# A deformable-convolution tokenizer with its sampling maps built pixels-on-partitions instead of transposed

## What was changed

The stem's pixels are cut into four chunks of 126 (six image rows each, 63 in the last). Positions are made as [32, 100] (taps and coordinates on partitions), flattened by two small transfers into one-partition rows, and spread to all 128 partitions by GpSimd's partition broadcast. With pixels on partitions, ScalarE makes |p - pixel| with a bias per partition, and VectorE min(d, 1) - 1 and the product of the two coordinates, straight into `wmapT`, in halves of two images (800 columns). The map transposes and their evictions are gone. Front work (stem, offsets, positions) now runs two tiles ahead and maps one tile ahead; the loops over tiles are unrolled. The shift of the second batch norm is row 96 of `wdcn`. The weights are quantised by VectorE (scale, clip) and ScalarE (round) between tiles; constants of the batch norms are repeated in memory, one row for each partition, and the first ones are loaded on ScalarE's queue.

```diff
-PK = 111
+ROWS = 6
+PK = ROWS * G1
+LASTK = PIX - (NK - 1) * PK
 # SyncE
+            def spread_positions(t):
+                sp.wait_ge(pxy_ready, t + 1)
+                if t > 0:
+                    sp.wait_ge(pall_ready, 2 * t)
+                for xy in range(2):
+                    sp.dma_start(view(prow[xy], [[TP, TAPS], [1, TP]]),
+                                 pxy[TAPS * xy:TAPS * (xy + 1), :]).then_inc(row_in, 16)
+            for t in range(NT):
+                if t + 2 < NT:
                     sp.wait_ge(stem_ready, IPT * t + IPT)
+                    load_x(sp, t + 2, t % 2)
+                spread_positions(t)
 # GpSimd
-            pool.wait_ge(S["quant_dve"], 4)
...
+            def broadcast_positions(t):
+                pool.wait_ge(row_in, 32 * t + 32)
+                if t >= 2:
+                    pool.wait_ge(absy_ready, MAPS * (t - 1))
+                for n, xy in enumerate((1, 0)):
+                    g.partition_broadcast(pall[t % 2][:, xy, :, :, :],
+                                          view(prow[xy], [[POS, IPT], [TP, TAPS], [1, POS]])).then_inc(pall_ready, 1)
+                    pool.wait_ge(pall_ready, 2 * t + n + 1)
 # TensorE
-                    if nxt and k < TAPS - 2:
-                        turn_map(n, k + 2)
-                mm(dcn_ps, notcls[:], shift2[:], start=False, stop=True).then_inc(dcn_ready, 1)
+                    n = C1 + 1 if k == 0 else C1
+                    m = mm(dcn_ps, view(samp[:n, k, 0, 0:1], [[1, TT]]), wdcn[:n, k, :], start=(k == 0), stop=(k == TAPS - 1))
+            def front_and_back(t):          # f = t + 2
+                sample(t, 0, 0, NK); turn_stem(f, 0); turn_stem(f, 1)
+                sample(t, 1, 0, NK); turn_stem(f, 2); turn_stem(f, 3)
+                sample(t, 2, 0, 2);  offsets(f)
+                sample(t, 2, 2, NK); sum_offsets(f)
+                sample(t, 3, 0, NK); stem(f + 1, 0)
+                dcn(t);              stem(f + 1, 1)
 # ScalarE, in place of the copies of the transposed maps
+                nc.scalar.activation(tentx[:, b, :, :], pall[t % 2][:PK, 1, b, :, :], ACT.Abs,
+                                     bias=pixneg[:, 0:1]).then_inc(absx_ready, 1)
+                nc.scalar.activation(wmapT[t % 2][:n, k, b, :, :], pall[t % 2][:n, 0, b, :, :], ACT.Abs,
+                                     bias=pixneg[:n, 1 + k:2 + k]).then_inc(absy_ready, 1)
 # VectorE
-                v.tensor_tensor(view(wmap[k % 4][:], [[G1, G1], [1, G1]]),
-                                view(tent[:, k, :], [[1, G1], [0, G1]]),
-                                view(tent[:, TAPS + k, :], [[0, G1], [1, G1]]), ALU.mult).then_inc(wmap_ready, 1)
+            def tent_x(t, q):               # tent_y the same, on wmapT
+                dve.wait_ge(absx_ready, 2 * t + q + 1)
+                b = tentx[:, HALF * q:HALF * q + HALF, :, :]
+                v.tensor_scalar(b, b, 1.0, 1.0, ALU.min, ALU.subtract).then_inc(tentx_ready, 1)
+            def weights_out(t, q, k):
+                v.tensor_tensor(w, w, tentx[:n, b, :, :], ALU.mult).then_inc(map_ready, 1)
+            def map_and_back(t):            # f, m = t + 2, t + 1
+                leaky(f, 2); leaky(f, 3); tokens(t - 1)
+                tent_x(m, 0); tent_y(m, 0, 0); weights_out(m, 0, 0); tent_y(m, 0, 1); weights_out(m, 0, 1)
+                sampled(t, 0)
+                tent_y(m, 0, 2); weights_out(m, 0, 2); tent_y(m, 0, 3); weights_out(m, 0, 3)
+                sampled(t, 1)
+                tent_x(m, 1); tent_y(m, 1, 0); weights_out(m, 1, 0)
+                sampled(t, 2); positions(f)
+                tent_y(m, 1, 1); weights_out(m, 1, 1); tent_y(m, 1, 2)
+                sampled(t, 3)
+                weights_out(m, 1, 2); leaky(f + 1, 0); leaky(f + 1, 1); tent_y(m, 1, 3); weights_out(m, 1, 3)
...
 # host
+    arr["bn1"] = np.tile(np.stack([n["L0_tok_bn1_" + s] for s in "gbmv"])[None], (64 + 49, 1, 1))
+    arr["bn2"] = np.tile(np.stack([n["L0_tok_bn2_" + s] for s in "gbmv"] + [n["L0_tok_dcn_b"]])[None], (C1 + 1, 1, 1))
```

More of the change, by code:

```diff
@@ L226, in build @@
         par_in = sem("par_in")
+        dcn_in = sem("dcn_in")
         x_in = [sem(f"x_in{u}") for u in range(2)]
@@ L239, in build @@
         off_evac = sem("off_evac")
-        offT_ready = sem("offT_ready")
+        sum_ready = sem("sum_ready")
         pxy_ready = sem("pxy_ready")
[L242 to L245, removed]
+        row_in = sem("row_in")
+        pall_ready = sem("pall_ready")
+        absx_ready = sem("absx_ready")
+        absy_ready = sem("absy_ready")
+        tentx_ready = sem("tentx_ready")
+        tenty_ready = sem("tenty_ready")
+        map_ready = sem("map_ready")
         samp_ready = sem("samp_ready")
@@ L516, in _, with stem @@
             mm = nc.tensor.matmul
-            def stem(t, u, c, first=False):
+            def stem(t, c):
                 if c == 0:
-                    pe.wait_ge(x_in[u], 32 if first else 16 * (t - u) + 32)
-                if not (first and c == 0):
+                    pe.wait_ge(x_in[t % 2], 32 * (t // 2) + 32)
+                if t > 0 or c > 0:
                     pe.wait_ge(hpix_ready, IPT * t + 2 * c)
@@ L529, in stem, with turn_stem @@
                             m.then_inc(stem_ready, 1)
-            def turn_stem(t, u, b, first=False):
+            def turn_stem(t, b):
                 pe.wait_ge(hpix_ready, IPT * t + b + 1)
-                if not (first and b < 2):
-                    pe.wait_ge(tr_evac, TG * t + b - 1)
+                if t > 0 or b >= 2:
+                    pe.wait_ge(tr_evac, IPT * t + b - 1)
                 for k in range(NK):
-                    m = nc.tensor.transpose(bank[b % 2][:C1, k * PK:(k + 1) * PK], hpix[u][:, b, k, :], ident[:PK, :PK])
+                    n = PK if k < NK - 1 else LASTK
+                    m = nc.tensor.transpose(bank[b % 2][:C1, k * PK:k * PK + n], hpix[t % 3][:n, b, k, :], ident[:n, :n])
                 m.then_inc(tr_ready, 1)
             def offsets(t):
-                pe.wait_ge(tr_evac, TG * t + IPT)
+                pe.wait_ge(tr_evac, IPT * t + IPT)
+                if t > 0:
+                    pe.wait_ge(pxy_ready, t)
                 for k in range(TAPS):
@@ L554, in turn_map @@
[L554 to L566, removed]
+                mm(sum_ps, idsum[:], offsb[:], start=True, stop=True).then_inc(sum_ready, 1)
@@ L567, in sample @@
+            def sample(t, b, k0, k1):
+                if k0 == 0:
+                    pe.wait_ge(map_ready, MAPS * t + NK * (b // HALF) + NK)
+                    if t > 0 or b >= 2:
+                        pe.wait_ge(samp_evac, IPT * t + b - 1)
                 for k in range(k0, k1):
-                    m = mm(samp_ps[b % 2][:C1, 0:TAPS * POS], hpix[u][:, b, k, :],
-                           wmapT[u][:, k, b, :, :], start=(k == 0), stop=(k == NK - 1))
+                    m = mm(samp_ps[b % 2][:C1, 0:TAPS * POS], hpix[t % 3][:, b, k, :], wmapT[t % 2][:, k, b, :, :],
+                           start=(k == 0), stop=(k == NK - 1))
@@ L570, in sample, with dcn @@
                 if k1 == NK:
                     m.then_inc(samp_ready, 1)
[L573 to L602, removed]
+            def dcn(t):
@@ new lines, in dcn @@
+                m.then_inc(dcn_ready, 1)
+            def front_and_back(t):
+                f = t + 2
+                new, old = f < NT, t >= 0
+                if old:
+                    sample(t, 0, 0, NK)
+                if new:
+                    turn_stem(f, 0)
+                    turn_stem(f, 1)
+                if old:
+                    sample(t, 1, 0, NK)
+                if new:
+                    turn_stem(f, 2)
+                    turn_stem(f, 3)
+                if old:
+                    sample(t, 2, 0, 2)
+                if new:
+                    offsets(f)
+                if old:
+                    sample(t, 2, 2, NK)
+                if new:
+                    sum_offsets(f)
+                if old:
+                    sample(t, 3, 0, NK)
+                if f + 1 < NT:
+                    stem(f + 1, 0)
+                if old:
+                    dcn(t)
+                if f + 1 < NT:
+                    stem(f + 1, 1)
@@ L623, in _ @@
-            tile(0, 0, True)
-            with pe.Fori(1, NT - 1, 2) as t:
-                for u in (1, 0):
-                    tile(t + (1 - u), u, True)
-            tile(NT - 1, 1, False)
+            front_and_back(-2)
+            front_and_back(-1)
+            pe.wait_ge(pool_const, 6)
+            pe.wait_ge(par_ready, 3)
+            for t in range(NT):
+                front_and_back(t)
             tr = nc.tensor.transpose
@@ L926, in _, with leaky, channels_out, offsets_out @@
         def _(act):
[L927 to L938 removed]
+            nc.scalar.dma_start(bn1[:], io["bn1"]).then_inc(stem_in, 16)
+            nc.scalar.dma_start(wstem[:], io["stem_rows"]).then_inc(stem_in, 16)
+            def leaky(t, b):
```

(186 more changed lines are left out.)

208 lines of the change are left out of this document (67 added, 141 removed).

## The program it belongs to

```python
h = leaky_relu(batchnorm(conv2d(x, stem_w, stem_b, 4)))      # 64 images 3x84x84 -> 96 x 21x21
offset = conv2d(h, off_w, off_b, 4)                          # 32 x 5x5: 16 taps, y and x
py = base_y + kh + offset_y;  px = base_x + kw + offset_x    # sampling positions
sampled = bilinear(h, py, px)                                # 96 x 16 taps x 25 positions
h = einsum("bckhw,ock->bohw", sampled, dcn_w) + dcn_b        # 192 x 5x5
h = leaky_relu(batchnorm(h))                                 # 25 tokens + cls token
h = h + attention0(layernorm(h)); h = h + quantised_ffn(layernorm(h))
h = h + attention1(layernorm(h)); h = h + moe8(layernorm(h)) # routed to one of 8 experts
```

## Baseline

| | |
|---|---|
| median of 3 runs | 1117.59 us (1115.12 to 1119.2) |
| the profiled execution's own time | 1113.21 us |
| its span | 1111.4 us |
| TensorE busy, whole span | 932.0 us (84%) |
| VectorE / ScalarE / GpSimd busy | 601.5 / 425.6 / 158.3 us |
| 240 to 360 us: TensorE, VectorE, ScalarE busy | 117.98, 65.61, 60.40 of 120 us, TensorE clock 1.00 |
| 90 to 120 us: TensorE busy, clock | 26.35 of 30 us, 0.73 |
| eviction of the samples, 96x400 (L1187) | 571 ns |
| eviction of a transposed map, 111x400 (L949) | 516 ns |
| stem input, issue to landing | 2.9 us |

### One profiled run, no edit

How to read it: one execution, slowest core, us unless ns; L and a number is a source line. 1 busy time by engine, 2 the same in 40 slices (tenths; PEclk the granted TensorE clock), 3 DMA queues, 4 the chain that set the end, 5 groups by cost and what they waited for, 6 DMA issues and landing times.

```text
span 1111.4 us, 20472 instructions
## 1 busy us (share of the span) xinstructions
PE 932.0 (84%) x7316; PEld 714.0 (64%) x7317; DVE 601.5 (54%) x1434; ACT 425.6 (38%) x834; POOL 158.3 (14%) x217
## 2 busy tenths in 40 slices
PE   2797999999999999998799954569888985439998
PEld 2674777777777777776476632357766763439997
DVE  4576455555555555553488867735666565303332
ACT  1352345454444444441244425624344432102221
POOL 0009100000000000000111024421212111231111
PEclk9998599999999999999599976665788775559999
DMA  6000000000000000120131000002222220031110
GB/s 167 20 14 13 9 5 12 12 12 12 12 12 12 12 12 28 53 124 2 38 141 67 29 28 27 28 10 33 38 32 37 32 38 5 24 98 41 58 49 14
DMA packets 53434, 39.29 MB, mean 35 GB/s; under 512 B 46120, under 2 KB 49782, under 8 KB 52994
## 3 DMA queue, kind: packets, MB, share of 16 engines
q1 hardware_dynamic: 51411, 34.92, 11.5%
q0 software_dynamic: 1984, 3.85, 1.2%
HBM read 30.84 MB, written 12.56 MB: 39 GB/s over the span
## 4 chain that ended last, share of the span: by engine, by line
PE 67%; DVE 16%; issue 5%; DMA 5%; ACT 3%; POOL 2%; SPq 1%; DVEq 0%; POOLq 0%; ACTq 0%
PE psum L568 15%; PE psum L559 9%; PE psum L605 8%; PE psum L902 5%; PE psum L653 4%; PE psum L913 4%; PE psum L526 3%; DMA rel_scratch<-se 3%; PE psum L537 2%; PE psum L802 2%; PE psum L814 2%; PE psum L659 1%; POOL slots_in L502 1%; PE psum L669 1%; PE psum L545 1%
## 5 line engine op out<-in xcount | busy, mean ns | idle before, releaser
L568 PE MATMUL psum<-wmapT,hpix 111*96 111x400 f32 x512 | 198.6, 520 | 0.0
L949 ACT ACTIVATE wmapT<-psum 111x400 f32<-111x400 f32 x256 | 132.2, 516 | 107.8 <-PE psum L559 107.8
L559 PEld LDWEIGHTS psum<-ident,wmap 100*111 100x111 f32 x1024 | 146.9, 192 | 27.2 <-DVE wmap L1181 10.9
L1181 DVE TENSOR_TENSOR wmap<-tent 100x441 f32<-100x441 f32 x256 | 156.0, 652 | 14.3 <-PE psum L559 4.5
L559 PE MATMUL psum<-ident,wmap 100*111 100x100 f32 x1024 | 151.8, 276 | 9.9 <-DVE wmap L1181 9.5
L605 PE MATMUL psum<-wdcn,samp 96*104 96x192 f32 x512 | 128.4, 344 | 4.6 <-DVE samp L1187 4.6
L568 PEld LDWEIGHTS psum<-wmapT,hpix 111*96 111x96 f32 x512 | 77.1, 166 | 59.2 <-issue 54.5
L1187 DVE COPY samp<-psum 96x400 f32<-96x400 f32 x64 | 36.5, 571 | 95.4 <-PE psum L568 95.4
L605 PEld LDWEIGHTS psum<-wdcn,samp 96*104 96x104 f32 x512 | 72.5, 178 | 7.7 <-DVE samp L1187 7.6
L653 PE MATMUL psum<-wqkv,xT 97*104 97x384 f32 (+1 forms) x128 | 62.8, 623 | 0.9 <-ACT xT L970 0.9
L1107 ACT ACTIVATE hT<-psum 128x768 f32<-128x768 f32 x20 | 16.2, 812 | 114.7 <-PE psum L902 114.7
(11 more groups left out here) (222 smaller groups left out, 1481.6 us busy)
## 6 DMA issues: line engine op xcount, KB each, us to landing
xcol<-in_xcol SPq DMA_DIRECT2D x32, 166.5 KB, 2.9
w<-in_e_w SPq DMA_DIRECT2D x1, 4656.0 KB
w<-in_e_w SPq DMA_DIRECT2D x1, 4608.0 KB
rel_scratch<-se SPq DMA_DIRECT2D x16, 248.6 KB
slots_in<-in_empty SPq DMA_DIRECT2D x1, 3860.0 KB
xg<-slots_in SPq DMA_DIRECT2D x20, 193.0 KB, 2.4
rel<-rel_scratch SPq DMA_DIRECT2D x64, 31.7 KB
wdcn<-in_dcn_w SPq DMA_DIRECT2D x1, 1152.0 KB
```

The costliest lines, as they stand in the source:

```text
L559: m = nc.tensor.transpose(bank[k % 2][:PK, j * TP:(j + 1) * TP], wmap[k % 4][:, j * PK:(j + 1) * PK], ident[:TP, :TP])
L568: m = mm(samp_ps[b % 2][:C1, 0:TAPS * POS], hpix[u][:, b, k, :], wmapT[u][:, k, b, :, :], start=(k == 0), stop=(k == NK - 1))
L949: nc.scalar.activation(view(wmapT[u][:], [[TAPS * POS, NK * IPT], [1, POS]], k * POS), view(bank[k % 2][:PK, 0:1], [[POS, NK * IPT], [1, P ...
L1181: v.tensor_tensor(view(wmap[k % 4][:], [[G1, G1], [1, G1]]), view(tent[:, k, :], [[1, G1], [0, G1]]), view(tent[:, TAPS + k, :], [[0, G1], ...
```

## Measured

| | before | after |
|---|---|---|
| median | 1116.36 us (1114.81 to 1119.2, 4 runs) | 1055.7 us (1052.65 to 1057.04, 4 runs) |
| span of the profiled execution | 1111.4 us | 1053.7 us |
| TensorE / VectorE / ScalarE / GpSimd busy | 932.0 / 601.5 / 425.6 / 158.3 us | 826.9 / 669.8 / 407.9 / 207.1 us |

A forecast was written before the change was run, and what follows sets the result against it. TensorE was taken to bound the tokenizer, with VectorE and the positions loop close behind. About 30 us a tile falls to 24.5, saving 82 us, with perhaps 5 given back; it predicted 1037 us, range 985 to 1090.

The forecast's parts named there:

- main step, the transposes: Tokenizer, TensorE: the change removes 64 map transposes a tile, 6.7 to 7.5 us of TensorE, all on the path.
- 6.7 to 7.5 us: Tokenizer, TensorE: time a tile of the removed map transposes, taken as 16 x 0.42 to 0.47 us.
- about 30 us a tile: Tokenizer before the change: sixteen steps of 0.80 us and the 19.4 us ahead of them, for 16 tiles.
- The allowance for waits, 24.5 us a tile: Tokenizer after: three engines close to each other cost some waits, so 24.5 us a tile, 82 us saved.
- floor of 22.5 to 23.5: Tokenizer after: TensorE time in us left in a tile once the map transposes are removed.
- the loop over positions: Across tiles: VectorE 12, small transfer 3, two GpSimd broadcasts 8 us; 23 us in all, level with TensorE.
- the slower kernel that the forecast feared: Tokenizer: if a broadcast takes 10 us, the loop is 35 us a tile, about 1193 us; chance of slower 0.10.
- 19 foretold: Tokenizer, VectorE: products, one-operand passes and old evictions together about 19 us a tile, just under TensorE.
- Quantising costs VectorE about 5 us inside spare time: Weight quantising: costs VectorE about 5 us, claimed to fit inside its spare time.
- The start gains little: Start of the kernel: little gain expected, no size given.
- May give back 5 us: Late constants and empty-row write: a shorter tokenizer to hide in, so they may give back 5 us.
- 82 were foretold: Tokenizer: saving in us over its tiles, taken as 15 x 5.5 at 24.5 us a tile.

## Afterwards

### Why the prediction was right in the sign and 19 us too low

The forecast was 1037 us, within 985 to 1090; measured were 1055.7. Its main step, the transposes, held. Its other terms were off in both directions, and that the total came so close is partly luck: the tokenizer gained 31 us more than foretold, and the parts around it lost 50 us more.

**Main cause: TensorE loses the map transposes.** The tokenizer was bound by TensorE and still is (120.00 of 120 us busy from 240 to 360 us). A tile went from 28.62 to 22.51 us. With 64 unread transposes a tile put back into the new kernel, tiles are 28.68 us apart again and the kernel takes 1151.98 us: the transposes are worth 96 us, the new order and the deeper pipeline nothing by themselves. The forecast's "6.7 to 7.5 us" a tile was somewhat high, as four transposes between products cost 0.38 us (0.71 for the step less 0.33 for the product), not 0.42 to 0.47: it read the first step of a tile, 0.80 us, which is longer than those behind it. Its "about 30 us a tile" does not follow from its own terms, as 16 x 0.80 and 19.4 are 32.2; the steady 28.62 stood further on in the profile.

**The allowance for waits, 24.5 us a tile, was too large.** It was put above the floor of 22.5 to 23.5 because three engines come close. TensorE ran at the floor. A GpSimd broadcast of 1600 columns took 1.9 to 3.0 us, not the estimated 4, and each row transfer 1.7 to 1.8 us, so the loop over positions, with the 12 us that the forecast gave VectorE in it, comes to about 19 us (an estimate) and stayed below TensorE; the slower kernel that the forecast feared, with broadcasts of 10 us, did not come about. VectorE was busy 106 of 120 us, that is 19.9 us a tile, against 19 foretold.

**"Quantising costs VectorE about 5 us inside spare time" missed a gain.** The passes did fit into spare time: the tiles beside them are 22.51 us apart. But moving the quantising alone, in the old kernel, gave 1095.27 us against 1116.28, 16 to 26 us less. GpSimd's passes had held up VectorE's: an addition that takes 0.36 us took 3.19 beside GpSimd's multiply, and two map products 5.70 us instead of 1.2. TensorE went idle, its granted clock fell to 0.50, that is 1.2 GHz, and two tiles took 82.78 us instead of 57.24. The signs were in the profile before: a clock of 0.73 from 90 to 120 us stood in its table. By the Trainium skill, "SBUF — State Buffer", in its list of terms, the two engines share a pair of ports that one of them holds for a whole instruction while the other is blocked; the trace agrees, as the 3.19 us addition ended at 86.32 us, 0.22 us after GpSimd's multiply.

**"The start gains little" was wrong by 40 us.** The first stem matmul came at 45.2 us instead of 17.3, and the stage from it to the first sample took 11.7 us longer. The diff moved the stem's constants from the head of SyncE's queue to ScalarE's queue. There they shared DMA engines with all the bulk that SyncE issued, and were used at 40.42 us instead of 12.53. With them back at the head of SyncE's queue the kernel took 1031.12 us; with only the 97 rows of the second batch norm loaded as 96 and 1, 1041.56. So the harm came from two edits that look harmless: the second queue, and one more row. For 7 us from 8 us on, one engine of sixteen moved 25 GB/s and nothing else did, so the 363.8 KB of the 97 rows take about 15 us there (363.8 / 25, an estimate). The Trainium skill, "DMA: Bandwidth & Descriptors", states in "Why a DMA increments its semaphore by 16 and not by 1" that a transfer is split over the largest number up to 16 that divides its rows, so 97 and 113 rows go to one engine, and in "Issuing engines are not separate DMA queues" that both queues end on the same engines. The trace agrees with both: the share of 0.07 is one engine, and the rows of the other queue delayed these. That the stem's constants are now repeated in memory cost at most 1.1 us: with them first in the queue, and still repeated, the first stem matmul came at 18.34 us against 17.27.

The 11.7 us behind the first stem matmul are not late loads. With the 97 rows split, everything came about 10 us earlier and the stage still took 46.4 us (46.2 in the kernel after, 34.5 before). VectorE works through the second batch norm there (61.69 to 70.47 us) and the whole first map (71.44 to 88.0 us), with 2.2 us of waits from 60 to 92 us. Both kernels make TensorE wait, ahead of the first sampling matmul, for VectorE's scaling of `wdcn`. Before, it stood ahead of the first map (at 28.73 us); now it stands behind the whole of it (at 87.93). The profile names no releaser for TensorE's last 4.93 us of idle time, but the scaling ended at 91.27 us and the matmul began at 91.37, and about the same 0.10 us lie between them in two other runs (71.93 and 72.03, 80.86 and 80.97), while the half of the map that this matmul reads was done at 78.1 us. No run moved the scaling, so this part is read from the traces and the kernel alone, and the rest of the 11.7 us is not split further.

**"May give back 5 us" at the end of the tokenizer: 10.9 us up to the attention's first product and about 3 ahead of it, mostly by another mechanism.** The forecast thought of late constants and of the write of empty rows. The late constants did cost something: VectorE waited 6.95 us for them, with work on the attention's weights queued ahead of the last tokens, so that these started 3.5 us after ScalarE's part instead of 0.4. The rest is GpSimd's: its first arithmetic operation after its broadcasts came 10.83 us late, with no releaser in the profile. With the bulk transfers (the empty rows and the expert weights) issued later 7.62 us remained; with two small operations put right behind the last broadcast, the gap moved there (9.54 us) and the kernel took 1042.77 us. In the old kernel without GpSimd's quantising, where no broadcast and no arithmetic came before, there was no gap. So it is a one-time price of the change from broadcasts to arithmetic, 7.6 us at the least; the longer ones (9.54 to 12.0 us) stood beside more DMA traffic, which was not tested by itself. The Trainium skill, "GPSIMD Engine Reference", section "Instruction dispatch", tells of about 6 us for loading code at the first call of a freshly loaded kernel, with no instruction to be seen. The gap here is of that kind and longer; that code is loaded in it is not seen in any run here.

In sum the stage with all the tokens gained 113.0 us of span where 82 were foretold: 25.5 of it are the disturbance that is gone (82.78 - 57.24), the rest, 87.5, is about 6 us a tile. The parts around it lost 55.3 where 5 were foretold. The forecast's own terms, 82 less and 5 more, give about 1040 us and not 1037.

### What to carry to other kernels

Here the engine that bounds the stage lost work and the stage followed almost one for one (64 transposes less, 6.1 us a tile less), so the rest of the forecast was in what the diff does to the start and the end. Read every moved load for the queue it leaves and for its number of rows (97 rows went through one DMA engine at 25 GB/s; as 96 and 1 the kernel was 14 us faster). Before pricing work that leaves GpSimd, look at what VectorE's passes and the granted clock did while it ran; and if GpSimd changes from broadcasts to arithmetic, do the first arithmetic operation early, in spare time.

### What the runs showed of the hardware that was not expected

- Two loads of 212 KB in all, issued within the first 4 us on a second queue, were not there before 40 us, though the DMA engines' mean share was 0.07 from 8 to 15 us and 0.06 from 33 to 40.
- The first GpSimd operation after a series of partition broadcasts waited 7.62 to 12.0 us (12.0 with the stem's constants at the head of SyncE's queue) with no releaser; memsets in between did not wait. Without broadcasts before it, the same operation followed its memset at once.
- A VectorE product of 800 columns took 2.39 us instead of 0.98 when it met a broadcast.
- After a disturbance of some 30 us the granted clock of the old kernel stayed at 0.50 from 110 to about 140 us, while TensorE was busy for 29.46 of these 30 us.
